# A fused Flamingo block on one core: GpSimd takes six of eight first layer norms, in another form, and TensorE's constant products move to the front

### Which function is being tuned?

```python
def norm(x):                                  # eps 1e-5
    return (x - mean(x)) / sqrt(var(x) + eps)

Q = heads(norm(x)) * 32 ** -0.5               # 8 heads of 32
logits = Q @ K.T + b - 1e30 * (1 - mask)
x = x + tanh(g_xattn) * (softmax(logits) @ V)
n = norm(x)
h = silu(n @ w_gate.T / 127) * (n @ w_up.T / 127)   # hidden size 768
x = x + tanh(g_ffn) * (h @ w_down.T / 127)
```

### What was edited?

The norms on GpSimd, first and second, become an add of a negated mean and a multiply; the negated mean is a new small instruction of GpSimd after the statistics that need it. The first norms of r = 4 to 7 go from VectorE to GpSimd, beside those of r = 2 and 3. The constant that the constant products read is written first, and 14 of these products are issued as soon as it is there; the later ones go from 30 products in six groups to 25 in eight. The lists of all engines are laid out anew; of them the diff shows the beginnings.

```diff
--- before.py
+++ after.py
@@ -55,7 +55,8 @@
 W_LIMIT = 2047.0
 H_SHRINK = 1.0 / 8.0
 SQUARES = 512
-WARM_UP = (8, 2, 4, 4, 9, 3)
+WARM_UP = (4, 3, 3, 3, 3, 3, 3, 3)
+FIRST_WARM_UP = 14
 K_LIMIT = 7500.0
 SHUT_OUT = -42496.0

@@ -132,7 +133,7 @@

 def norm1_on_pool(step):

-    return step[0] == "norm1" and step[1] in (2, 3)
+    return step[0] == "norm1" and step[1] in (2, 3, 4, 5, 6, 7)

 
 CODES = {"br": "bias_row", "mc": "mask_cast", "mt": "mask_t", "eb": "exp_bias", "fr": "fill_row", "ft": "fill_t",
@@ -146,48 +147,48 @@

 ORDER = {
     "sp": """
-        qn2 wn0 qn3 wn1 qn4 nn1 wn2 qn5 qn6 nn2 qn7 fi0 nn3 fi1 nn4 nn5 nn6 fi2 fi3 fi4 fi5 fi6 fi7""",
+        wn0 qn2 qn3 wn1 qn4 wn2 qn5 nn1 nn2 fi0 nn3 qn6 nn4 qn7 fi1 nn5 fi2 nn6 fi3 fi4 fi5 fi6 fi7""",
     "pe": """
-        wu4 wu0 wu2 wu5 ks0 qs0.0 mt qs0.1 wu3 rm0.0 rm0.1 rm0.2 rm0.3 ks1 wu1 mx0 qs1.0 qs1.1 sc0.0 rm1.0 sc0.1 rm1.1
...
+        wu3 ks0 wu7 wu1 qs0.0 qs0.1 wu6 mt qs1.0 wu2 rm0.0 rm0.1 rm0.2 rm0.3 qs1.1 wu5 rm1.0 mx0 rm1.1 rm1.2 sc0.0 sc0.1
...
     "dve": """
-        sa0 fr kp0 sa1 br na0 kr0 na1 sa2 du0 kp1 mc ks0 mt eb rm0.0 rm0.1 rm0.2 rm0.3 du1 du2 sa3 ks1 sa4 sa5 sa6 rm1.0
-        rm1.1 rm1.2 rm1.3 rm2.0 sa7 na4 du3 rm2.1 rm2.2 rm2.3 na5 at0.0 at0.1 na6 sb0 ys na7 du4 du5 ft rm3.0 at1.0
...
+        sa0 kp0 kr0 mc sa1 na0 br na1 du0 sa2 du1 ks0 kp1 mt sa3 rm0.0 rm0.1 rm0.2 rm0.3 rm1.0 eb sa4 sa5 du2 rm1.1
+        rm1.2 rm1.3 sa6 fr ks1 du3 at0.0 at0.1 rm2.0 sb0 rm2.1 rm2.2 sa7 rm2.3 ft rm3.0 rm3.1 rm3.2 at1.0 at1.1 du4 sb1
...
     "act": """
-        ha0 ha1 qs0.0 qs0.1 ha2 wc0 wc1 mx0 qs1.0 qs1.1 sc0.0 sc0.1 wc2 oc0.0 sc0.2 sc0.3 ha3 sq0 mx1 sq1 oc0.1 sc1.0
...
+        ha0 ha1 wc0 qs0.0 qs0.1 qs1.0 ha2 wc1 qs1.1 mx0 sq0 sc0.0 sc0.1 ha3 sc0.2 sc0.3 oc0.0 mx1 ha4 oc0.1 sc1.0 sc1.1
...
     "pool": """
-        sa0 sa1 la0 sa2 na2 la1 kp1 la2 sa3 sa4 sa5 na3 la3 sa6 sa7 la4 at0.0 at0.1 la5 sb0 nb0 lb0 at1.0 at1.1 la7 sb1
-        nb1 la6 lb1 hs0.0 hs0.1 at2.0 hs0.2 at2.1 hs0.3 hs0.4 sb2 nb2 hs0.5 lb2 kp2 hs1.0 hs1.1 hs1.2 hs1.3 hs1.4 at3.0
...
+        sa0 sa1 la0 la1 sa2 na2 kp1 sa3 la2 na3 sa4 na4 sa5 la3 sa6 na5 at0.0 at0.1 na6 sb0 nb0 la4 lb0 sa7 at1.0 at1.1
+        la5 sb1 nb1 hs0.0 na7 lb1 la6 kp2 hs0.1 hs0.2 at2.0 at2.1 hs0.3 hs0.4 hs0.5 sb2 nb2 lb2 kp3 hs1.0 hs1.1 hs1.2
...
 }

 
@@ -311,6 +312,7 @@
         mv = sb("mv", [P, NLB, 2, 2], F32)
         var_eps = sb("var_eps", [P, NLB, 2], F32)
         rstd = sb("rstd", [P, NLB, 2], F32)
+        neg_mean = sb("neg_mean", [P, NLB, 2], F32)
         mask_raw = sb("mask_raw", [B * NC, P], I32)
         mask_f = sb("mask_f", [B * NC, P], F32)
         mask_k = sb("mask_k", [P, B * NC], F32)
@@ -594,11 +596,11 @@

         @block.gpsimd
         def _(pool):
+            pool.memset(ones_b[:, :], 1.0).then_inc(pool_done, 1)
             for m in (bias_row[:, :, :], fill_row[:, :, :], ident32[:, :], ident16[:, :], identb[:, :], sum_cols[:, :, :]):
                 pool.memset(m, 0.0).then_inc(pool_done, 1)
             pool.memset(neg_half[:, :], -0.5).then_inc(pool_done, 1)
             pool.memset(ones32[:, :], 1.0).then_inc(pool_done, 1)
-            pool.memset(ones_b[:, :], 1.0).then_inc(pool_done, 1)
             pool.memset(ones16[:, :], 1.0).then_inc(pool_done, 1)
             pool.memset(head_rows[:, :], 0.0).then_inc(pool_done, 1)
             pool.wait_ge(pool_done, 11)
@@ -625,6 +627,8 @@
                         pool.tensor_scalar(var_eps[:, place % NLB, :], mv[:, place % NLB, :, 1], LN_EPS,
                                            1.0 / Q_SCALE_SQ if step[1] == 1 else 1.0, ALU.add, ALU.mult
                                            ).then_inc(var_eps_ready, 1)
+                        if step[1] == 2 or norm1_on_pool((step[0].replace("stats", "norm1"), step[2])):
+                            pool.tensor_scalar(neg_mean[:, place % NLB, :], mv[:, place % NLB, :, 0], -1.0, None, ALU.mult)
                         pool.wait_ge(var_eps_ready, place + 1)
                         pool.tensor_tensor(rstd[:, place % NLB, :], var_eps[:, place % NLB, :], neg_half[:, :],
                                            ALU.pow).then_inc(rstd_ready, 1)
@@ -637,8 +641,8 @@
                         pool.wait_ge(normed1, plan.nth[step])
                         for i in range(2):
                             ins = pool.tensor_scalar(norm32[:, slot, i, :], x_sb[:, 2 * r + i, :],
-                                                     mv[:, slot, i, 0:1], rstd[:, slot, i:i + 1],
-                                                     ALU.subtract, ALU.mult)
+                                                     neg_mean[:, slot, i:i + 1], rstd[:, slot, i:i + 1],
+                                                     ALU.add, ALU.mult)
                         ins.then_inc(normed1, 1)
                     elif kind == "norm2":

@@ -1147,6 +1151,10 @@

         @block.tensor
         def _(pe):
+            pe.wait_ge(pool_done, 1)
+            for _ in range(FIRST_WARM_UP):
+                pe.matmul(bank32(Y_BANK), ones_b[:, :], ones_b[:, :].unsqueeze(1).to_broadcast((P, HG, P)),
+                          start=True, stop=True)
             pe.wait_ge(pool_done, CONSTS)

             def open_work(step):
```

More of the change, by code:

```diff
@@ L148 @@
     "sp": """
-        qn2 wn0 qn3 wn1 qn4 nn1 wn2 qn5 qn6 nn2 qn7 fi0 nn3 fi1 nn4 nn5 nn6 fi2 fi3 fi4 fi5 fi6 fi7""",
+        wn0 qn2 qn3 wn1 qn4 wn2 qn5 nn1 nn2 fi0 nn3 qn6 nn4 qn7 fi1 nn5 fi2 nn6 fi3 fi4 fi5 fi6 fi7""",
     "pe": """
-        wu4 wu0 wu2 wu5 ks0 qs0.0 mt qs0.1 wu3 rm0.0 rm0.1 rm0.2 rm0.3 ks1 wu1 mx0 qs1.0 qs1.1 sc0.0 rm1.0 sc0.1 rm1.1
-        rm1.2 sc0.2 wo0.0 sc0.3 rm1.3 rm2.0 rm2.1 rm2.2 mx1 wo0.1 wd0.0 wd0.1 sc1.0 sc1.1 rm2.3 sc1.2 at0.0 sc1.3 at0.1
-        ft mx2 wo1.0 sc2.0 sc2.1 wo1.1 wd1.0 wd1.1 rm3.0 sc2.2 sc2.3 at1.0 at1.1 wo2.0 rm3.1 rm3.2 rm3.3 nt0 wo2.1 wd2.0
@@ L154 @@
[L154 to L163, removed]
@@ L164 @@
-    "dve": """
-        sa0 fr kp0 sa1 br na0 kr0 na1 sa2 du0 kp1 mc ks0 mt eb rm0.0 rm0.1 rm0.2 rm0.3 du1 du2 sa3 ks1 sa4 sa5 sa6 rm1.0
-        rm1.1 rm1.2 rm1.3 rm2.0 sa7 na4 du3 rm2.1 rm2.2 rm2.3 na5 at0.0 at0.1 na6 sb0 ys na7 du4 du5 ft rm3.0 at1.0
[L167 to L172, removed]
@@ L173 @@
-    "act": """
-        ha0 ha1 qs0.0 qs0.1 ha2 wc0 wc1 mx0 qs1.0 qs1.1 sc0.0 sc0.1 wc2 oc0.0 sc0.2 sc0.3 ha3 sq0 mx1 sq1 oc0.1 sc1.0
[L175 to L183, removed]
@@ L184 @@
-    "pool": """
-        sa0 sa1 la0 sa2 na2 la1 kp1 la2 sa3 sa4 sa5 na3 la3 sa6 sa7 la4 at0.0 at0.1 la5 sb0 nb0 lb0 at1.0 at1.1 la7 sb1
-        nb1 la6 lb1 hs0.0 hs0.1 at2.0 hs0.2 at2.1 hs0.3 hs0.4 sb2 nb2 hs0.5 lb2 kp2 hs1.0 hs1.1 hs1.2 hs1.3 hs1.4 at3.0
[L187 to L190, removed]
+        wu3 ks0 wu7 wu1 qs0.0 qs0.1 wu6 mt qs1.0 wu2 rm0.0 rm0.1 rm0.2 rm0.3 qs1.1 wu5 rm1.0 mx0 rm1.1 rm1.2 sc0.0 sc0.1
@@ new lines @@
+        wu0 sc0.2 sc0.3 rm1.3 wo0.0 ks1 mx1 wo0.1 wd0.0 wd0.1 sc1.0 sc1.1 at0.0 at0.1 rm2.0 rm2.1 sc1.2 sc1.3 rm2.2
+        wo1.0 rm2.3 wu4 wo1.1 wd1.0 wd1.1 ft rm3.0 mx2 rm3.1 rm3.2 sc2.0 at1.0 nt0 at1.1 sc2.1 sc2.2 hi0.0 wo2.0 hi0.1
+        rm3.3 sc2.3 hi0.2 hi0.3 wo2.1 wd2.0 wd2.1 hi0.4 mx3 at2.0 hi0.5 sc3.0 sc3.1 do0.0 at2.1 hi1.0 sc3.2 ks2.0 sc3.3
+        do0.1 do0.2 hi1.1 ks2.1 wo3.0 hi1.2 hi1.3 rm4.0 rm4.1 do0.3 wo3.1 wd3.0 wd3.1 rm4.2 rm4.3 hi1.4 at3.0 hi1.5 mx4
+        do0.4 at3.1 rm5.0 sc4.0 hi2.0 sc4.1 hi2.1 sc4.2 sc4.3 hi2.2 hi2.3 rm5.1 do0.5 wo4.0 hi2.4 hi2.5 rm5.2 rm5.3
@@ new lines @@
+        wo4.1 wd4.0 wd4.1 do1.0 mx5 do1.1 at4.0 sc5.0 sc5.1 at4.1 hi3.0 ks3.0 ks3.1 sc5.2 sc5.3 hi3.1 wo5.0 hi3.2 rm6.0
+        hi3.3 rm6.1 rm6.2 wo5.1 wd5.0 wd5.1 rm6.3 do1.2 do1.3 hi3.4 do1.4 mx6 hi3.5 sc6.0 sc6.1 at5.0 do1.5 hi4.0 at5.1
+        sc6.2 sc6.3 hi4.1 do2.0 do2.1 rm7.0 wo6.0 hi4.2 rm7.1 wo6.1 wd6.0 wd6.1 rm7.2 do2.2 rm7.3 hi4.3 hi4.4 mx7 at6.0
+        do2.3 sc7.0 sc7.1 hi4.5 at6.1 wo7.0 hi5.0 sc7.2 sc7.3 do2.4 do2.5 hi5.1 fs wo7.1 wd7.0 wd7.1 do3.0 do3.1 at7.0
+        at7.1 hi5.2 hi5.3 do3.2 do3.3 hi5.4 do3.4 do3.5 hi5.5 hi6.0 do4.0 do4.1 hi6.1 hi6.2 do4.2 do4.3 hi6.3 hi6.4
@@ new lines @@
+        do4.4 do4.5 nt7 hi6.5 do5.0 do5.1 hi7.0 hi7.1 do5.2 do5.3 hi7.2 hi7.3 do5.4 do5.5 hi7.4 hi7.5 do6.0 do6.1 do6.2
+        do6.3 do6.4 do6.5 do7.0 do7.1 do7.2 do7.3 do7.4 do7.5""",
+    "dve": """
+        sa0 kp0 kr0 mc sa1 na0 br na1 du0 sa2 du1 ks0 kp1 mt sa3 rm0.0 rm0.1 rm0.2 rm0.3 rm1.0 eb sa4 sa5 du2 rm1.1
+        rm1.2 rm1.3 sa6 fr ks1 du3 at0.0 at0.1 rm2.0 sb0 rm2.1 rm2.2 sa7 rm2.3 ft rm3.0 rm3.1 rm3.2 at1.0 at1.1 du4 sb1
+        pr0.0 pr0.1 du5 pr0.2 rm3.3 pr0.3 kp2 pr0.4 at2.0 at2.1 pr0.5 ks2.0 sb2 pr1.0 pr1.1 kp3 pr1.2 rm4.0 rm4.1 pr1.3
+        rm4.2 rm4.3 at3.0 pr1.4 pr1.5 at3.1 rm5.0 ys pr2.0 pr2.1 sb3 pr2.2 pr2.3 fi0 rm5.1 rm5.2 rm5.3 pr2.4 pr2.5 at4.0
+        du6 at4.1 ks3.0 pr3.0 sb4 pr3.1 rm6.0 rm6.1 rm6.2 pr3.2 pr3.3 rm6.3 pr3.4 du7 at5.0 fi1 pr3.5 at5.1 pr4.0 sb5
+        pr4.1 rm7.0 rm7.1 pr4.2 rm7.2 rm7.3 pr4.3 pr4.4 at6.0 at6.1 pr4.5 ck sb6 fi2 fs pr5.0 pr5.1 at7.0 at7.1 pr5.2
```

(20 more changed lines are left out.)

### Where does the old version spend its time?

The page is one execution under the profiler, slowest core; times in us unless marked ns, Lnnn a source line. Parts: engine busy times, 40 slices in busy tenths (PEclk is TensorE's granted clock), DMA queues, the critical chain, the costliest instruction groups (busy, mean ns, idle before and its releaser), DMA issues.

```text
span 149.2 us, 3758 instructions
## 1 busy us (share of the span) xinstructions
PE 128.0 (86%) x1283; PEld 96.5 (65%) x1283; DVE 107.9 (72%) x283; ACT 91.0 (61%) x202; POOL 108.0 (72%) x157
## 2 busy tenths in 40 slices
PE   0899586999697997899989997999899899699970
PEld 0346363676365784799866975887586788587860
DVE  4989799999925993799758677696673977546722
ACT  3235998798495865744567858675686544475500
POOL 7478948779899999978871378949649679876600
PEclk9999999999999999999999999999999999999999
DMA  4599999184700499640230020300300532200222
GB/s 148 148 332 371 370 208 121 37 161 89 143 0 4 79 201 173 129 90 23 67 57 0 7 70 0 75 0 4 69 1 0 40 107 70 71 6 0 70 81 77
DMA packets 30976, 13.80 MB, mean 93 GB/s; under 512 B 24532, under 2 KB 30184, under 8 KB 30952
## 3 DMA queue, kind: packets, MB, share of 16 engines
q1 hardware_dynamic: 30912, 13.51, 39.8%
q10 hardware_dynamic: 40, 0.01, 0.0%
HBM read 5.52 MB, written 2.10 MB: 51 GB/s over the span
## 4 chain that ended last, share of the span: by engine, by line
POOL 41%; PE 22%; DVE 14%; issue 8%; DMA 7%; ACT 6%; SPq 1%; DVEq 0%; ACTq 0%; POOLq 0%
POOL norm L651 13%; PE ps L1406 8%; PE ps L1430 6%; POOL rstd L629 5%; POOL x_sb L668 5%; POOL q_parts L658 5%; DVE stats L923 5%; POOL h L675 4%; DMA n_t<-norm 4%; POOL norm L658 4%; DMA x_sb<-in_x_dram 3%; DVE gated L1107 2%; DVE h L1118 2%; PE ps L1338 2%; ACT norm L711 2%
## 5 line engine op out<-in xcount | busy, mean ns | idle before, releaser
L1406 PE MATMUL ps<-n_t,w_gu_t 128*128 128x256 f16 x384 | 47.6, 273 | 3.1 <-DVE h L1118 1.9
L1406 PEld LDWEIGHTS ps<-n_t,w_gu_t 128*128 128x128 f16 x384 | 36.0, 98 | 11.0 <-DVE h L1118 4.0
L675 POOL TENSOR_TENSOR h<-h 128x256 f16<-128x256 f32 x48 | 31.4, 673 | 9.0 <-ACT h L833 8.8
L1107 DVE SCALAR_TENSOR_TENSOR gated<-tanh_h,ps 128x256 f32<-128x256 f32 x48 | 19.9, 415 | 15.1 <-ACT tanh_h L824 14.7
L1430 PE MATMUL ps<-w_d_t,h 128*128 128x256 f16 x192 | 24.7, 273 | 0.9 <-DVE x_sb L900 0.9
L824 ACT ACTIVATE tanh_h<-ps 128x256 f32<-128x256 f32 x48 | 18.0, 380 | 12.2 <-PE ps L1406 11.9
L1063 DVE TENSOR_REDUCE max_cols<-ps 128x4 f16<-128x512 f32 x32 | 20.7, 682 | 4.6 <-PE ps L1263 4.4
L1118 DVE SCALAR_TENSOR_TENSOR h<-ps,gated 128x256 f32<-128x256 f32 x48 | 20.4, 424 | 4.5 <-POOL h L675 2.8
L776 ACT ACTIVATE probs<-ps,exp_bias 128x512 f32<-128x512 f32 x32 | 20.8, 686 | 3.3 <-PE ps L1310 3.0
L833 ACT ACTIVATE h<-h 128x256 f16<-128x256 f32 x48 | 19.0, 412 | 4.5 <-DVE h L1118 3.6
L1430 PEld LDWEIGHTS ps<-w_d_t,h 128*128 128x128 f16 x192 | 18.2, 98 | 4.0 <-issue 2.0
(11 more groups left out here) (97 smaller groups left out, 183.7 us busy)
## 6 DMA issues: line engine op xcount, KB each, us to landing
x_sb<-in_x_dram SPq DMA_DIRECT2D x8, 256.0 KB, 8.7
out_dram<-x_sb SPq DMA_DIRECT2D x8, 256.0 KB, 2.2
kv<-in_ctx_dram SPq DMA_DIRECT2D x4, 256.0 KB, 6.3
w_raw<-in_L_ffn_w_gate_dram SPq DMA_DIRECT2D x1, 768.0 KB, 7.9
w_raw<-in_L_ffn_w_up_dram SPq DMA_DIRECT2D x1, 768.0 KB, 9.6
w_raw<-in_L_ffn_w_down_dram SPq DMA_DIRECT2D x1, 768.0 KB, 9.5
q_stacks<-q_parts SPq DMA_TRANSPOSE x12, 3.3
n_t<-norm SPq DMA_TRANSPOSE x6, 3.2
```

Of the source, the lines that this page charges most:

```text
L675: pool.tensor_tensor(h16[:, r % 2, m, 1, :], h32[:, n % NHB, :], h16[:, r % 2, m, 0, :], ALU.subtract).then_inc(h_low, 1)
L1107: mine(dve.scalar_tensor_tensor(out=gated[:, n % 2, :], in0=tanh_h[:, n % 2, :], scalar=1.0, in1=got[:, 0:SH], op0=ALU.add, op1=ALU.mult))
L1406: ins = pe.matmul(dst, lhs, rhs, start=(w == 0 and (k, l) == terms[0]), stop=(k, l) == terms[-1], skip_group_check=True)
```

### What were the times without the change?

| what | before |
|---|---|
| time, median of 3 runs | 151.34 us (151.26 to 153.39) |
| the profiled execution: its time, its span | 151.04 us, 149.2 us |
| TensorE matmul busy | 128.0 us, 86% of the span |
| VectorE busy | 107.9 us, 72% |
| ScalarE busy | 91.0 us, 61% |
| GpSimd busy | 108.0 us, 72% |
| GpSimd's share of the chain that ended last | 41% |

### What happened to the run time?

Faster: a run takes 5.3% less time than it did.

| kernel | time, median | ratio to the kernel before, 95% interval |
|---|---|---|
| before | 151.3 us | 1 |
| after | 143.66 us (142.66 to 144.08) | 0.947 [0.943, 0.951] |

The kernel is 7.6 us faster.

What follows compares the result with a forecast made beforehand. The prediction held VectorE to bound the kernel up to about 40 us and TensorE to be nearly full later, GpSimd's share in between. Terms of 2.5 + 1 + 2 = 5.5 us gave 146 us from 151.3, range 141.5 to 152.5.

Steps and rivals of the forecast that it cites:

- the cheaper norm: GpSimd's norms as add and multiply: some 7 us saved on the chain, of which perhaps 2 us count.
- the move of norms off VectorE: 8 norm pieces of half batches 4 to 7 take 3.2 us off full VectorE; 2 to 3 us come back.
- the early constant products: TensorE's first constant products start some 3 us sooner; about 1 us counts, as real work waits for loaded, normed data.
- The price itself: GpSimd's add-form norm costs about a subtraction of two tensors, saving some 0.55 us a piece, 9 us over 16 second norms.
- what TensorE lets through: Of the norm's 7 us on the chain perhaps 2 count, as TensorE has little idle time left late.
- The other side: Add costs as much as subtract: 9.9 us fall on GpSimd, 157 us; slower by over 2% had chance 0.18.

### Why was the prediction right, and which term was off?

The forecast was 146 us, with a range of 141.5 to 152.5 us; 143.66 us was measured. Direction and range held. Of the three terms that made up the 5.5 us (2 us for the cheaper norm, 2.5 us for the move of norms off VectorE, 1 us for the early constant products), the norm's carried the whole result and was far too small, and the other two bring nothing beyond it. That the sum came within 2.4 us of the result is in part luck: the 5.7 us missing in one term and the 3.5 us too much in the other two partly cancel.

**The main cause is the price of the norm on GpSimd.** With the form alone changed, subtraction into an addition of the negated mean, in the old order of work and with the old split of the norms, the kernel took 143.71 us, as long as with the whole change. With the whole change and a subtraction in place of the addition it took 155.8 us, of which up to some 3 us are a lower clock of TensorE (its busy time is 132.6 us against 129.3 us in the kernel after). A piece of 128 x 256 elements takes 0.56 us with the addition and 1.22 us with the subtraction, buffers and number of instructions being the same.

**The price itself was estimated well.** The forecast took the add form to cost about what a subtraction of two tensors costs, and so to save 0.55 us a piece; it saved 0.67 us. On the chain that gives 16 x 0.67 = 10.7 us for the second norms, less 8 small negations of 0.22 us: 8.9 us, where 7 were forecast. Of these, 7.7 us reached the end of the kernel.

**The step that failed is what TensorE lets through.** The forecast let 2 of its 7 us count, as TensorE "has little idle time left late". It was read from one stretch, 80 to 90 us, the one in which TensorE was full. Over the nine stretches of 10 us from 40 to 130 us it was idle for 7.5 us in the kernel before and for 1.5 us with the form alone: 6.0 of the 7.3 us between the two traces lie there. The chain of the kernel before pointed that way, with GpSimd at 41% and TensorE at 22%: most of TensorE's time wasn't on the path that set the end, and a full stretch tells nothing of the waits in the ones beside it. In the kernel after TensorE's share of the chain is 70%.

**The early constant products, forecast at 1 us, bring nothing.** With the first 14 products held back until all constants were there, the kernel took 142.90 us; the interval of its ratio, 0.929 to 0.948, overlaps that of the whole change, 0.943 to 0.951. The first products of attention begin at 14.31 us, later than the 13.89 us before: ScalarE stands ahead of them with the weights, for whose load it waited until 11.81 us. They may even cost something: with the moved norms back on VectorE, the kernel took 146.87 us with early and 145.69 us with late products, and in the traces TensorE's clock fell to 0.50 from 16 to 18 us with the early ones and stayed at 1.00 with the late ones; the executions of the former lie too far apart (143.74 to 147.09 us) to show it.

**The move off VectorE, forecast at 2.5 us, is worth about 3 us, but shown only inside the new order.** The forecast held VectorE, busy for 9.73 of 10 us from 30 to 40 us, to be what sets the time up to there. With the form alone VectorE is busy for 9.73 us in that stretch too, and the kernel is as fast as with the whole change. In the new order, with the first products held back, putting the four half batches' norms back on VectorE took the kernel from 142.90 to 145.69 us, with VectorE at 9.6 of 10 us from 20 to 40 us. In the old order with the new form the same move made the kernel slower, 148.43 against 143.71 us: part of that began before the first moved norm, and part came where ScalarE, whose list was left as it was, sat idle for 4.0 us until a moved norm was done, with a second norm ready behind it. Over the form alone, order, move and early products together give nothing, 143.66 against 143.71 us. The new order with the new form but neither the move nor the early products is at 145.69 us, 2.0 us above the old order with the new form; the intervals of these two (0.952 to 0.971 and 0.937 to 0.961) overlap, so that the new order by itself costs what the move returns is likely and not shown. The forecast gave the order no term.

The Trainium skill, GPSIMD Engine Reference, section "Performance versus the Vector engine", counts VectorE as the engine for elementwise work, some two times as fast in an add of two tensors. The traces agree on the direction for the norm, by less (in the median a piece takes 0.41 us on VectorE, 0.56 us on GpSimd), and yet the move to the slower engine paid inside the new order, where the faster one was full.

**The other side was named rightly, its price in part by luck.** The forecast said that if the addition cost as much as the subtraction, the norms moved to GpSimd would delay the second norms by some 6 us and lead to 157 us. The whole change with the subtraction made that case, at 155.8 us: the first norms of two half batches, 2.4 us each, stand ahead of a second norm on GpSimd, and TensorE is idle from 40 to 42 us. But the second norms start later than in the kernel before by 1.9 us at the first (38.56 against 36.64 us) and 4.2 us at the last (130.18 against 125.96 us), and up to some 3 us of the time came from TensorE's lower clock, which the forecast didn't name.

### What carries over to other kernels?

Where an engine holds a large share of the chain that ended last, first try its costliest instruction in another form of the same arithmetic; here one operation was worth 5% of the kernel. Judge how much of a shortened wait can reach the end by the idle time of the next engine over the whole length in which the wait recurs, not by its fullest stretch. Change order, split and form one at a time: a new order that brings nothing by itself can hide behind a good instruction.

### What did the runs show of the hardware?

- GpSimd's instruction with one tensor and two scalars takes 1.22 us on 128 x 256 elements as subtract and multiply, and 0.56 us as add and multiply, with the operands in the same buffers. Why it does so no run here shows.
- VectorE instructions on 128 x 4 elements took 1.07 to 1.20 us and ended together with a subtraction of two tensors on GpSimd; beside GpSimd's norm, which reads one tensor, they took 0.24 to 0.35 us. The Trainium skill, SBUF — State Buffer, section "Summary: rules for kernel authors", says of VectorE and GpSimd at the same time that in some of VectorE's modes, or when VectorE has two inputs from SBUF while GpSimd's instruction reads SBUF, the one that issues second is blocked until the first is done. The rows beside the subtraction agree, as the ends coincide within 0.02 us; whether VectorE was in such a mode no row shows, and beside the norm, which reads SBUF as well, the same instructions weren't held up.
- TensorE's granted clock fell to 0.50 after gaps near the start: in the kernel after with the norms put back on VectorE, TensorE was busy for 1.25 and 0.68 of 2 us from 12 to 16 us, and the clock was at 0.50 from 16 to 18 us. In the same kernel with the first products held back until all constants were there it was busy for 2.00 and 0.90 of 2 us there, and the clock stayed at 1.00.
